# A fused attention and FFN layer on eight cores: the second phase reordered over its row tiles

**Trace summary.** One profiled execution on the slowest core, in us unless ns is written; L12 is line 12 of the kernel. 1 busy time (PEld: TensorE's weight loads), 2 busy tenths in 40 slices (PEclk: granted clock), 3 DMA queues, 4 the chain that ended last, 5 costly groups with the idle time before them and its releaser, 6 DMA issues.

```text
span 600.5 us, 9441 instructions; the slowest of 8 cores (593.4 to 600.5 us)
## 1 busy us (share of the span) xinstructions
PE 573.0 (95%) x2704; PEld 261.3 (44%) x2704; DVE 459.7 (77%) x633; ACT 317.7 (53%) x610; POOL 294.9 (49%) x153
## 2 busy tenths in 40 slices
PE   1999979999999999999999999999999999999887
PEld 1444434444444444544444444444444444444333
DVE  5264798578479512767999999999998899999876
ACT  3577624735627344246565555546464655556452
POOL 2040270170340844138575757475666757475763
PEclk9999989999999999999999999999999999999899
DMA  8879777776755299865445565664546555666334
GB/s 195 192 162 177 194 184 174 159 158 126 182 114 106 53 154 171 140 201 159 72 140 141 176 140 175 134 177 126 160 143 156 159 141 176 125 191 126 86 87 176
DMA packets 120962, 90.27 MB, mean 150 GB/s; under 512 B 105424, under 2 KB 105424, under 8 KB 120656
## 3 DMA queue, kind: packets, MB, share of 16 engines
q1 hardware_dynamic: 118464, 79.71, 53.7%
q0 software_dynamic: 2448, 9.96, 9.4%
HBM read 55.57 MB, written 16.78 MB: 120 GB/s over the span
## 4 chain that ended last, share of the span: by engine, by line
PE 86%; DMA 5%; DVE 4%; DVEq 2%; issue 1%; SPq 1%; ACT 1%; ACTq 1%; POOL 0%; POOLq 0%
PE mm L453 18%; PE att L482 17%; PE ffp L497 16%; PE att L404 6%; PE mm L392 6%; PE ffp L404 6%; PE att L392 4%; PE ffp L392 4%; PE mm L404 4%; DMA wa<-wk 2%; DMA xa<-x 2%; DVE y L667 1%; DMA ring<-xa 1%; DVEq L630 1%; DVEq L662 1%
## 5 line engine op out<-in xcount | busy, mean ns | idle before, releaser
L983 POOL TENSOR_TENSOR kacc<-kacc,ring 128x1024 f32<-128x1024 f32 x30 | 65.7, 2190 | 122.5 <-ACT ring L851 69.0
L1021 POOL TENSOR_TENSOR ring<-ring,zr 128x1024 bf16<-128x1024 bf16 x32 | 60.8, 1901 | 125.9 <-DVE zr L727 125.9
L482 PE MATMUL att<-wa,ring 128*128 128x512 bf16 x512 | 115.7, 379 | 1.7 <-DMA ring<-ring 1.6
L453 PE MATMUL mm<-wq_sb,lnT 128*128 128x512 bf16 x512 | 116.4, 379 | 0.0
L497 PE MATMUL ffp<-wd_sb,ring 128*128 128x512 bf16 x464 | 106.6, 383 | 2.2 <-DMA ring<-xa 2.2
L1013 POOL TENSOR_TENSOR gt<-gt,ring 128x1024 f32<-128x1024 f32 x32 | 75.4, 2358 | 8.5 <-DMA ring<-bffn 8.5
L1017 POOL TENSOR_TENSOR gt<-gt,ring 128x1024 f32<-128x1024 f32 x32 | 75.5, 2359 | 4.4 <-ACT xa L883 4.4
L482 PEld LDWEIGHTS att<-wa,ring 128*128 128x128 bf16 x512 | 50.0, 98 | 62.6 <-issue 2.6
L453 PEld LDWEIGHTS mm<-wq_sb,lnT 128*128 128x128 bf16 x512 | 50.1, 98 | 60.2
L497 PEld LDWEIGHTS ffp<-wd_sb,ring 128*128 128x128 bf16 x464 | 45.7, 99 | 58.7 <-issue 5.5
L871 ACT ACTIVATE nm<-rsum 128x1 f32<-128x1 f32 x32 | 6.5, 203 | 117.4 <-DVE gt L764 117.4
(11 more groups left out here) (106 smaller groups left out, 755.3 us busy)
## 6 DMA issues: line engine op xcount, KB each, us to landing
gt<-x SPq DMA_DIRECT2D x32, 512.0 KB, 4.1
out<-gt SPq DMA_DIRECT2D x31, 512.0 KB, 2.9
xa<-x SPq DMA_DIRECT2D x29, 512.0 KB, 4.9
wq_sb<-wf SPq DMA_DIRECT2D x8, 512.0 KB, 5.4
wa<-wk POOLq DMA_DIRECT2D x4, 512.0 KB, 15.1
wq_sb<-wq POOLq DMA_DIRECT2D x4, 512.0 KB, 11.4
xa<-wp POOLq DMA_DIRECT2D x4, 512.0 KB, 22.2
wa<-wv POOLq DMA_DIRECT2D x2, 1024.0 KB, 14.9
```

Of the source, the lines that this page charges most:

```text
L453: m = e.matmul(mm[h], lnT_tile(c, n), w_cols(wq, c, 512 * h), start=(c == 0), stop=(c == 7))
L482: m = e.matmul(bank[2 + g], qT(n)[:, 128 * c:128 * (c + 1)], w_half(wa, c, g), start=(c == 0), stop=(c == 7))
L983: e.tensor_tensor(ksr[:] if n == NT - 1 else kacc[:], kacc[:], kts(n), ALU.add).then_inc(kac, 1)
L1021: e.tensor_tensor(heads(qtm(n)), heads(qtm(n)), zs(n).broadcast_to([128, 16, 64]), ALU.mult).then_inc(qzd, 1)
```

**Timings so far.**

| | us |
|---|---|
| time, median of 3 runs (range) | 603.02 (602.86 to 603.73) |
| time of the profiled execution | 602.15 |
| its span on the slowest core (all cores) | 600.5 (593.4 to 600.5) |
| TensorE matmul busy | 573.0 (95% of the span) |
| VectorE busy | 459.7 (77%) |
| ScalarE busy | 317.7 (53%) |
| GpSimd busy | 294.9 (49%) |
| TensorE's share of the chain that ended last | 86% |

**Reference program.**

```python
x = x + attn(_layernorm(x))
x = x + ffn(_layernorm(x))

def attn(x):                      # 16 heads of 64
    q, k, v = split(x @ W_qkv.T)
    q, k = exp(-0.5 * q**2), exp(-0.5 * k**2)
    kv = einsum('bhnd,bhne->bhde', k, v)
    z = 1 / (einsum('bhnd,bhd->bhn', q, k.sum(axis=2)) + 1e-6)
    out = einsum('bhnd,bhde,bhn->bhne', q, kv, z)
    return out @ W_proj.T + b_proj

def ffn(x):                       # blocks of 32 along each row
    xd, wd = dequantised(x), dequantised(weight)   # to the FP6 E2M3 grid, one scale per block
    return xd @ wd.T + bias
```

**Change tried.** In the second phase the FFN product of tile n is issued after the projection of tile n+4 (before: n+2), and Q of tile n after the projection of tile n-6 (before: n-4). Buffers are added for that: ten row tiles in place of eight, five transposed FFN inputs in place of three, seven Q tiles in place of four, eight normalisers in place of four. The projections of tiles 27, 29 and 31 go to the PSUM banks that Q used, and a projection from tile 27 on waits for the first residual of the tile before the last one. The second residuals of tiles 20 to 28 are a ScalarE copy and a GpSimd addition; tiles 22 to 28 are stored by GpSimd's own queue. The last two tiles' transposes are DMA transposes like all others, and the last product is no longer cut into halves by inputs. In the first phase the FFN weight's row blocks are quantised one, two, two and three in groups 1 to 4. The core of the diff:

```diff
+LAG = 4
+QLEAD = 6
+
+COPIED = 20
+
+STORED = 22
+
+WQUANT = ((), (0,), (1, 2), (3, 4), (5, 6, 7))
 
...
+    def pro(n):
+        return mm01[:] if n > NT - 6 and n % 2 == 1 else att[:]
+
     def ffo(n):
-        return mm01[:] if n == NT - 3 else att[:] if n == NT - 2 else ffp[:]
+        return mm01[:] if n == NT - 3 else att[:] if n in (NT - 5, NT - 2) else ffp[:]
 
     cst = sem("cst")
...
 
     def xs2(n):
-        return gt[:, ((n + 4) % 8) * D:((n + 4) % 8 + 1) * D]
+
+        i = n % 10
+        return gt[:, ((i + 4) % 8) * D:((i + 4) % 8 + 1) * D] if i < 8 else lnT[:].bitcast(F32)[:, (i - 6) * D:(i - 5) * D]
 
     def x1_loaded(n):
...
     def qtm(n):
-        return slot(n % 4)
+        return slot(n % 7) if n % 7 < 4 else lnt(n % 7 - 4)
 
     def qT(n):
         return slot((4, 10, 16, 13)[n % 4])
 
     def xdT(n):
-        return slot((9, 11, 12)[n % 3])
+        return slot((9, 11, 12, 14, 15)[n % 5])
 
     def l2s(n):
         return xa[:, (n % 2) * D:(n % 2 + 1) * D]
...
-        return lnT[:].bitcast(F32)[:, D * (n % 2):D * (n % 2 + 1)]
+        return lnT[:].bitcast(F32)[:, D * (4 + n % 4):D * (5 + n % 4)]
 
     def zs(n):
-        return zr[:, (n % 4) * 16:(n % 4 + 1) * 16]
+        return zr[:, (n % 8) * 16:(n % 8 + 1) * 16]
 
     def heads(ap):
         return ap.rearrange("p (b k) -> p b k", k=64)
...
+    def normalised(n):
+        return [m for m in range(3, NT) if n == m - 3 - (m > NT - 5)]
+
     def sync_program(e):
         def load1(n):
...
                 load1(n + 4)
-            if n == 7:
-                wf_load(0)
-                wf_load(1)
+            if n in (8, 11):
+                wf_load(n // 11)
+
 
             for g in range(1, NG - 1):
-                if n == STARTS[g] + AHEAD + 2:
-                    for j in range(2 * g - 2, 2 * g):
+                for j in WQUANT[g]:
+                    if n == (NT - 1 if j == 7 else STARTS[g] + AHEAD + 2):
                         wd_transpose(j)
                         if j + 2 < 8:
...
+        for n in range(1, NT + 1):
+            xd_transpose(n - 1)
             if n + 2 < NT:
                 q_transpose(n + 2)
-            if 2 <= n < NT - 4:
-                e.wait_ge(rs2, n - 1)
-                store(n - 2)
-            if n >= 3 and n + 5 < NT:
-                e.wait_ge(sto[(n - 3) % 8], 16 * ((n - 3) // 8 + 1))
+            if LAG <= n < COPIED + LAG:
+                e.wait_ge(rs2, n - LAG + 1)
+                store(n - LAG)
+            if n in (26, 27):
+                e.wait_ge(rsp, n - 25)
+                store(n - 6)
+                e.wait_ge(sto[(n - 6) % 8], 16 * ((n - 6) // 8 + 1))
+                load2(n + 4)
+            if 3 <= n < 25:
+                if n >= 5:
+                    e.wait_ge(sto[(n - 5) % 8], 16 * ((n - 5) // 8 + 1))
+                else:
+
+                    e.wait_ge(qmm, 4 * n)
                 load2(n + 5)
 
-        for n in range(NT - 6, NT - 3):
-            e.wait_ge(rsp, n - NT + 7)
-            store(n)
         for n in range(NT - 3, NT - 1):
-            e.wait_ge(rs2, n - 2)
+            e.wait_ge(rs2, COPIED + n - NT + 4)
             store(n)
         for h in range(2):
-            e.wait_ge(rs2, NT - 3 + h)
+            e.wait_ge(rs2, COPIED + 3 + h)
             e.dma_start(out=out_d[128 * (NT - 1):128 * NT, 512 * h:512 * (h + 1)],
                         in_=xs2(NT - 1)[:, 512 * h:512 * (h + 1)]).then_inc(sto[7], 16)
         for s in range(8):
-            e.wait_ge(sto[s], 16 * (NT // 8) + (16 if s == 7 else 0))
+            stored = sum(n % 8 == s for n in range(NT) if not STORED <= n < NT - 3)
+            e.wait_ge(sto[s], 16 * (stored + (s == 7)))
+        for s in range(NT - 3 - STORED):
+            e.wait_ge(stp[s], 16)
 
     def tensor_program(e):
         def tr_ln(n):
...
                 if n > 0:
-                    e.wait_ge(rs1, n)
+                    e.wait_ge(rs1, n if n < NT - 5 else n - 1)
+                    if n == NT - 5:
+                        e.wait_ge(qsq, 2 * NT)
                 else:
                     for c in range(4, 8):
                         merged(e, c)
                 e.wait_ge(qtr[n % 4], 16 * (n // 4 + 1))
...
+                if n in (NT - 5, NT - 3):
+                    e.wait_ge(rs1, n + 4 if n == NT - 5 else NT)
+                elif n > COPIED:
+
+                    before = {NT - 4: NT - 6, NT - 2: NT - 5, NT - 1: NT - 4}
+                    e.wait_ge(fcp, before.get(n, n - 1) - COPIED + 1)
                 elif n > 0:
                     e.wait_ge(rs2, n)
             for c in range(8):
-                m = e.matmul(bank[4 + g], xdT(n)[:, 128 * c:128 * (c + 1)], w_cols(wd, c, 512 * g),
+                m = e.matmul(ffo(n)[:, 512 * g:512 * (g + 1)], xdT(n)[:, 128 * c:128 * (c + 1)], w_cols(wd, c, 512 * g),
                              start=(c == 0), stop=(c == 7))
...
 
-        for n in range(NT - 2):
+        for n in range(NT):
             proj(n, 0)
...
-        e.wait_ge(tel, 1)
-        ffn_half(p, 0, range(8))
-        e.wait_ge(xqh, 1)
-        tail_transposes(q, range(4))
-        ffn_half(p, 1, range(8))
-        e.wait_ge(xqh, 2)
-        e.wait_ge(tel, 2)
-        tail_transposes(q, range(4, 8))
-        e.wait_ge(fcp, 3)
-        ffn_half(q, 0, range(4))
-        ffn_half(q, 1, range(4))
-        e.wait_ge(tel, 3)
-        ffn_half(q, 0, range(4, 8))
-        ffn_half(q, 1, range(4, 8))
+            for m in ((2 * n + 4, 2 * n + 5) if n < 2 else (n + QLEAD,)):
+                if m < NT:
+                    q_half(2 * m)
+                    q_half(2 * m + 1)
+            if LAG <= n < NT - 1:
+                ffn(n - LAG, 0)
+                ffn(n - LAG, 1)
+        for n in range(NT - LAG - 1, NT):
+            ffn(n, 0)
+            ffn(n, 1)
 
     def vector_program(e):
...
                 done += 1
-            quant_w(2 * g - 2)
+            quant_w(WQUANT[g][0])
             ln_step(done)
             done += 1
-            quant_w(2 * g - 1)
+            for j in WQUANT[g][1:]:
+                quant_w(j)
             for h in range(2):
                 for c in range(8):
...
-            e.scalar_tensor_tensor(x, att[:], 1.0, x, ALU.mult, ALU.add,
+            e.scalar_tensor_tensor(x, pro(n), 1.0, x, ALU.mult, ALU.add,
                                    accum_out=rsum[:, q:q + 1]).then_inc(rs1, 1)
 
         def residual2(n):
             x = xs2(n)
             e.wait_ge(xf, n + 1)
             e.wait_ge(fmm, 2 * n + 2)
-            e.tensor_tensor(x, ffp[:], x, ALU.add).then_inc(rs2, 1)
+            e.tensor_tensor(x, ffo(n), x, ALU.add).then_inc(rs2, 1)
+
+        def quant2(n):
+            e.wait_ge(nr2, n + 1)
+            if n >= 2:
+                e.wait_ge(xtr[(n - 2) % 3], 16 * ((n - 2) // 3 + 1))
+            quant(l2s(n), xds(n), xq, tr[:, 0:192].bitcast(F32))
 
         for n in range(NT):
             residual1(n)
             if n >= 1:
-                e.wait_ge(nr2, n)
-                if n >= 3:
-                    e.wait_ge(xtr[n % 3], 16 * (n // 3))
-                quant(l2s(n - 1), xds(n - 1), xq, tr[:, 0:192].bitcast(F32))
-            if n + 3 < NT:
-                normaliser(n + 3)
-            if 2 <= n < NT - 4:
-                residual2(n - 2)
-
+                quant2(n - 1)
+            if LAG <= n < COPIED + LAG:
+                residual2(n - LAG)
+            for m in normalised(n):
+                normaliser(m)
+        quant2(NT - 1)
+        residual2(NT - 3)
+        residual2(NT - 2)
         n = NT - 1
-        t = tr[:, 0:192].bitcast(F32)
-        am, s6, inv = t[:, 0:32], t[:, 32:64], t[:, 64:96]
-        e.wait_ge(nr2, NT)
-        e.tensor_reduce(am, blk(l2s(n)), AX.X, ALU.max, apply_absolute_value=True)
-        e.drain()
-        e.tensor_scalar(s6, am, 64.0 / 7.5, 64e-30, ALU.mult, ALU.max)
-        e.drain()
-        e.reciprocal(inv, s6)
-        e.drain()
-        e.wait_ge(xtr[(n - 2) % 3], 16 * ((n - 2) // 3 + 1))
-        for h in range(2):
-            o, b = 512 * h, 16 * h
-            e.tensor_tensor(blk(y8[:, o:o + 512]), blk(l2s(n)[:, o:o + 512]),
-                            inv[:, b:b + 16].broadcast_to([128, 16, 32]), ALU.mult, saturate=False)
-            e.drain()
-            e.tensor_tensor(blk(xds(n)[:, o:o + 512]), blk(y8[:, o:o + 512]),
-                            s6[:, b:b + 16].broadcast_to([128, 16, 32]), ALU.mult).then_inc(xqh, 1)
-        for m in range(NT - 3, NT - 1):
-            x = xs2(m)
-            e.wait_ge(xf, m + 1)
-            e.wait_ge(fmm, 2 * m + 2)
-            e.tensor_tensor(x, ffo(m), x, ALU.add).then_inc(rs2, 1)
         x = xs2(n)
         e.wait_ge(xf, NT)
...
             e.wait_ge(fmm, 2 * n + 2)
-            if n == NT - 4:
-                e.wait_ge(rsp, 1)
+            if n >= COPIED + 4:
+                e.wait_ge(rsp, n - COPIED - 3)
             e.activation(ffc(n), ffo(n), AF.Copy, bias=0.0).then_inc(fcp, 1)
 
-        def evict_last(n, o, width, k):
```

(91 more changed lines are left out.)

**Predicted.** The prediction took TensorE to set the time, with gains only where it stands idle or slow. Its sum was 603 - 8 - 3 + 1, given as about 592.5 us, range 587.5 to 600.

**After the run.** The edit cost 0.73% of the run time.

The changed kernel took 606.03 us (median of 6 runs, 605.08 to 606.74), the kernel before 602.76 us (6 runs, 600.58 to 603.73). The ratio is estimated at 1.0073, with a 95% interval of 1.0045 to 1.0100 (the quotient of the two medians is 1.0054): slower, by 3.3 us between the medians, where a gain of about 10 was forecast. The ratios leave out a run in the slower state, in which the cores of one die show a lower granted clock, as one of ten (703.38 us) did in the first experiment.

The account below looks back on a forecast made before the run.

Parts of the forecast that it names:

- the third weight block in group 4: First phase, group 4: three quantisations delay its sums, but six PSUM banks should cover that; no cost in the sum.
- 7 to 8.5 us from the end of the second phase: End of the second phase: 7 to 8.5 us back from 8.6 us of TensorE's waits, slow product and own transposes.
- one weight block in group 1 in place of two: First phase, group 1: TensorE's 3.1 us wait for VectorE's sums behind two quantisations should go with one, gaining 3 us.
- eight products back to back: Second phase's end: three projections and five FFNs, about 3.5 us each, need about 28 of the 36.6 us.
- What follows TensorE's last product: After the last FFN product: the last residual and store were to stay as they are.
- four FFNs, 14 us: Behind the last projection: four FFNs, 14 us, cover the last tile's residual, layernorm, quantisation and DMA transpose, 12 to 14 us.
- The opening of the second phase: Start of the second phase: no FFN to hide behind, Q's transposes for tiles 4 and 5 behind a quantisation; 1 us allowed.
- The slower case that the prediction named: Q's transposes late in five opening tiles, 2.24 + 1.68 us each, giving about 611 us; slower by over 0.2%: chance 0.12.

Follow-up runs that it names:

- the first experiment: The changed kernel with the weight blocks quantised two, two, two, two again, the second phase staying as changed; 604.39 us against 602.96, ratio 1.0026.

**Why the prediction was wrong.**

The prediction was 592.5 us (its own terms, 603 - 8 - 3 + 1, give 593); it measured 606.03, against 602.76 before. Two steps failed. One put the third weight block in group 4 at nothing; it cost 5.8 us and is the cause that the kernel became slower. The other took 7 to 8.5 us from the end of the second phase, of which nothing came. Kernels with parts of the change give the terms, by their medians:

| term | forecast, us | measured, us |
|---|---|---|
| second phase and what follows it | -8 + 1 | +1.4 (602.96 before to 604.39 with the new order alone; the ratio's interval is 0 to +0.53%, so this can be nothing) |
| one weight block in group 1 in place of two | -3 | -4.1 (604.39 to 600.26, from the new order with two blocks in every group to the changed kernel without VectorE's work on the third block of group 4) |
| the third block in group 4 | 0 | +5.8 (600.26 to 606.03) |

**The main cause of the slower time: the third weight block in group 4.** The step that failed was "three in group 4 delay its sums, but six PSUM banks should cover that". It asked neither when the block's load would land nor what would run beside it. On the chip VectorE first waited 2.3 us for the block's load (1.2 to 2.3 us on the eight cores) and then worked beside GpSimd's additions, its two large operations taking 2.8 and 3.0 us and not 1.2. TensorE filled its banks, stood 4.2 us and ran 1.7 us longer behind the wait. The length of the wait for the load was not what counted: in the five profiles with the third block TensorE stood 4.15 to 4.17 us on 36 of 40 cores, for waits of 0.9 to 2.9 us, and 1.9 us on the four where the block's first small operation still began ahead of GpSimd's additions. That the additions are what made VectorE late is read from these traces; no run moved them. Group 4 grew by 5.8 to 6.8 us on the eight cores in the profiled run, and with VectorE's operations of that block alone left out the kernel took 600.26 us, 5.8 less, and faster than before.

**Group 1: the right stall, on two cores of eight.** The step was that one block in group 1 takes away a 3 us wait. It did, and with it the slow products behind the wait: group 1's sums went from 27.2 and 25.9 us to 20.9. But in the kernel before only these two cores had it. VectorE had waited 6.2 and 4.8 us there for the load of a row tile, against 2.2 to 4.1 on the others, and the second block then ran into the same additions; on the other six the sums took at most 21.9 us. The page shows the slowest core alone, and spans of 593.4 to 596.7 us on the other six were a sign that most cores had no such wait. The change took 5 to 6 us from two cores and added about 6 to all. With the quantisation changed alone the kernel took 605.00 us against 602.96.

**The end of the second phase: nothing of the 7 to 8.5 us came.** The step that failed counted eight products back to back behind the last rounds with Q. It saw the waits of the old end and not the pace of the engine behind TensorE. With Q six tiles ahead a closing round of TensorE is 6.9 us, while VectorE's residual, quantisation and normaliser take 8.87 us a tile as long as normalisers remain. So TensorE waited anew on core 0: 3.5 us for ScalarE's copies, which stand behind a layernorm that waits for VectorE, 2.4 us and a slow product for Q's transpose, 0.5 and 0.6 us for others. The second phase took 325.3 to 328.9 us against 326.1 to 327.0. The waits moved when their order was turned: with Q's transposes and the copies issued earlier the kernel took 604.94 us. That VectorE is what they moved to is read from the traces and was not tested by itself.

**What follows TensorE's last product grew.** The prediction let it stay. It went from 3.2 to 4.8 us to 4.1 to 6.9, as GpSimd had the additions and stores of more tiles and on some cores ended last. Cutting these additions to 32 columns brought it to 3.5 to 4.2 us but the time only from 606.03 to 605.32, while TensorE then waited 1.0 to 2.2 us for the last tile's transpose. So four FFNs, 14 us, did not quite cover the last tile's residual to transpose there, which the prediction put at 12 to 14 us.

**The opening of the second phase** was sized rightly: 1 us was allowed, and TensorE waited 0.4 to 1.2 us there for one transpose of Q. The slower case that the prediction named, five opening tiles late by 3.9 us each, did not come.

**What to carry to other kernels.**

Before work is moved to a place where banks or buffers should hide it, price it there: when does its input arrive, and which other engine starts beside it at that moment? A product stream that is moved ahead leaves shorter rounds behind it; compare those with the work of the second busiest engine in them, not with that engine's average over the phase; here that reading comes from traces and not from a run that tests it. And where the metric is the slowest core, look on all cores for a wait before counting on it: one taken from two cores and given to eight is a loss.

**What the runs showed of the hardware.**

VectorE's operations with two tensors from SBUF stretch beside some of GpSimd's additions: 2.81 and 2.98 us against 1.23 in group 4, and the five additions took 12.80 us together, 2.56 each, where single ones later in the same trace take 2.13. So VectorE's two lost 1.6 and 1.8 us, less than one addition takes, and the five additions lost 2.1 us together. A small operation with one such input, 128 x 32, stretched too, from 0.18 us to 0.72 there and to 2.07 us on another core, while the reduction beside the additions stayed at 1.22 us. The Trainium skill, SBUF — State Buffer, section "SBUF: two separate sides", says that the two engines share a pair of ports as an exclusive lock, and that VectorE takes it for operations with two SBUF inputs; by that rule, the two large operations of group 4 agree. The second phase does not: there the same two operations (lines 662 and 664) took 1.22 us at every one of 32 tiles, and on core 0 59 of the 64 lay wholly within operations of GpSimd. For that part the measurement decides, and what sets the two cases apart is open.

```profile
576.99 2.38 POOL L994 TENSOR_TENSOR lnT<-lnT,ring 128x1024 f32<-128x1024 f32 x1
...
578.23 1.22 DVE L662 TENSOR_TENSOR y<-xa,tr 128x1024 fp8e4<-128x1024 f32 x1
```

This is the changed kernel's timeline on core 0; the operation starts and ends within the addition. Spans on GpSimd are rough in these views, but VectorE's 1.22 us is the same at all tiles.

A tenth of a microsecond decided 4 us. Five profiled kernels quantise a third block in group 4, which makes 40 cores. On four of them its load was waited for 0.75 to 0.84 us, its small operation began up to 0.1 us ahead of GpSimd's additions, TensorE then stood 1.9 us and group 4 took 19.5 us. On the other 36 the small operation began behind the start of the additions. There the wait for the load was anything from 0.88 to 2.85 us, and TensorE stood 4.15 to 4.17 us all the same. So VectorE's delay beside GpSimd comes in steps, and a later load changed it by nothing within a step.

And a stall can cost more than itself. Behind 4.2 us of idle time the next products took 1.7 us longer, at a mean granted clock of 0.66 and 0.77 in the two stretches of 3 us from 201 us on, so that part of each ran at the lower of the clock's two levels (1.2 and 2.4 GHz). Behind 2.44 us a product took 5.30 us, not 3.62, at 0.66 from 570 to 575 us. Behind 1.90 us of idle time, on one of the four cores of the shorter stall, the sums ran at their usual 2.32 us and a granted clock of 1.00.
